# Cross-attention on eight cores: second batch's keys and values interleaved with the first batch's attention, one-bank natural scores, one order list for each engine

## What was changed

- The context, the key stack and their splits are laid out by batch, each padded to 376 tokens, where before the two batches stood side by side in 750 columns.
- Keys are taken in steps of one half (128 of the 256 key columns) in place of both halves. Values are made in four bank visits, two for each batch (chunks 0 and 1, then chunk 2), in place of three visits of two chunks. Many of the second batch's steps stand between natural scores and scores of the first batch.
- Natural scores take one bank a head, in turn in banks 2 and 3, and VectorE takes the maximum of one head at a time (64 reductions of 375 columns). Before, a step had two heads in two banks, four banks in all (32 reductions of 750 columns). The transposed maxima take a turn in the same two banks.
- Keys of batch 1 go to banks 0 and 1, as do its values and the output of batch 0; `FOLD_BANKS`, `XA_BANK` and `K_BANKS` are dealt anew.
- The LoRA of the output is made once for both batches (16 matmuls of 224 columns) in place of once for each (32 of 112 columns).
- The folds stand among the last query steps, and the query LoRA factors are loaded earlier.
- Each engine has a list of its own in place of the shared `ORDER`.

```diff
-K_BANKS = (6, 4, 5, 7)
-XA_BANK = 4
-FOLD_BANKS = (5, 7, 5, 7, 5, 7, 5, 7)
-V_BANKS = (3, 4, 5)
-NAT_BANKS = ((0, 1), (2, 3))
+INV_PARTS = 4
+XA_BANK = 7
+FOLD_BANKS = (5, 4)
+K_BANKS = (6, 7, 0, 1)
+V_VISITS = [(0, (0, 1), 5), (0, (2,), 4), (1, (0, 1), 0), (1, (2,), 1)]
+N_BANKS = (2, 3)
 S_BANKS = (7, 6)
...
-ORDER = attention_order()
...
+PE_ORDER = """
+q*56 xa fold*2 q*4 fold*2 q*3 fold q fold xab k*2 fold*2 k*5 v*7 k*4 v*3 k*11 v*3 k*4 v k v k v k v nat*2 k v nat v
+nat k nat v nat k nat v nat v*2 nat*2 v*2 nat*4 k nat*2 v*3 turn nat v nat v nat v nat v nat v nat v nat v nat
+score nat score nat v nat score*2 nat v nat score nat v nat score*2 nat pv turn nat score*2 nat v nat score v
+nat score nat v score nat v nat v nat score*2 nat v nat den v nat*2 pv score v score nat*2 v score v score pv
+score*2 nat v nat score pv nat turn score*2 nat*2 pv nat score nat o nat score*2 nat o nat score nat o nat score
+nat score den nat score nat o score nat score o score nat o score*2 pv score nat o*2 turn pv*3 o score*2 den
+score o score*2 o score o score*2 o*2 score*2 o*2 score*2 pv*2 den o pv o*7 oa o*2 oend o oend o*2 oend o*3 oend
+"""
...
+DVE_ORDER = """
+wql*2 xl0 wql*7 qabl wql*7 kvabl wql kva*2 xal kva*2 kvl*2 kva*2 kvl*2 kva*2 ql*4 kvl*4 kl*2 max*12 kl max*4 kl
+max*26 oabl inv max*2 inv max inv*2 max norm max*2 atl max*11 wol max*2 inv*3 max inv max norm max atl wol*3
+inv*4 norm atl inv*4 norm atl tol add*5
+"""
...
+SP_ORDER = """
+x*2 wq x*2 wq*3 x wq x wq*3 qab x*2 kvab wq*7 c wkv c*3 wkv c wkv*6 c*11 q_st*3 k_st*3 q_st k_st wo one wo k_st
+max k_st*3 wo oab max wo res wo max wo*3 max out*5
+"""
...
-            def natural(u, p):
-
+            def n_bank(u, i):
+
+                w = (HEADS + 1) * u + i
+                size = len(N_BANKS)
+                if w < size:
+                    pe.wait_ge(q_lo_set, N_BANKS[w] - Q_BANK + 1)
+                elif (w - size) % (HEADS + 1) == HEADS:
+                    pe.wait_ge(m_neg, (w - size) // (HEADS + 1) + 1)
+                else:
+                    pe.wait_ge(max_done, HEADS * ((w - size) // (HEADS + 1)) + (w - size) % (HEADS + 1) + 1)
+                return N_BANKS[w % size]
+
+            def natural(n):
+
+                u, i = n // HEADS, n % HEADS
                 h, b = UNITS[u]
-                n = PAIRS * u + p
...
-                cols, _ = nat_cols(b)
-                for e in range(2):
-                    j, r = (2 * p + e) // RH, (2 * p + e) % RH
-                    mm = pe.matmul(ps[0:NQ, NAT_BANKS[n % 2][e], 0:NTE], qst[0:STK, h * JH + j, r, b, :],
-                                   kst[0:STK, h * JH + j, cols], start=True, stop=True)
-                mm.then_inc(nat_done, 1)
+                j, r = i // RH, i % RH
+                if r == 0:
+                    pe.wait_ge(q_in[j], STACK_IN)
+                    pe.wait_ge(k_in[b][j], STACK_IN)
+                pe.matmul(ps[0:NQ, n_bank(u, i), 0:NTE], qst[0:STK, h * JH + j, r, b, :], kst[0:STK, b, h * JH + j, :],
+                          start=True, stop=True).then_inc(nat_done, 1)
...
-                dst = ps[0:LST, T_BANKS[b], 0:NQ]
+                dst = ps[0:LST, T_BANK, 0:ROWS]
                 for kk in range(KC):
-                    pe.matmul(dst, a_st[:, kk, :], at_hi[:, kk, b, :], start=(kk == 0), stop=False)
-                    mm = pe.matmul(dst, a_even[:, kk, :], at_lo[:, kk, b, :], start=False, stop=(kk == KC - 1))
+                    pe.matmul(dst, a_st[:, kk, :], at_hi[:, kk, :, :], start=(kk == 0), stop=False)
+                    mm = pe.matmul(dst, a_even[:, kk, :], at_lo[:, kk, :, :], start=False, stop=(kk == KC - 1))
                 mm.then_inc(ta_done, 1)
...
-                    bank = NAT_BANKS[n % 2][0]
-                    dve.tensor_reduce(maxima[:, u % 2, 2 * i:2 * i + 2], ps[0:NQ, bank:bank + 2, off:off + NT], AX.X,
-                                      ALU.max).then_inc(max_done, 1)
+                    bank = N_BANKS[((HEADS + 1) * u + i) % len(N_BANKS)]
+                    dve.tensor_reduce(maxima[:, u % 2, i:i + 1], ps[0:NQ, bank, 0:NT], AX.X, ALU.max).then_inc(max_done, 1)
```

More of the change, by code:

```diff
@@ L78 @@
 O_BANKS = ((0, 1), (2, 3))
[L79 to L124, removed]
@@ L127, in attention_order @@
[L127 to L166, removed]
@@ L169, with steps @@
-ORDER = attention_order()
+T_BANK = 4
+ACT_LOADS = 2
+def steps(order):
+    seen, out = {}, []
+    for word in order.split():
+        kind, _, count = word.partition("*")
+        for _ in range(int(count or 1)):
+            out.append((kind, seen.setdefault(kind, 0)))
+            seen[kind] += 1
+    return out
+PE_ORDER = """
+q*56 xa fold*2 q*4 fold*2 q*3 fold q fold xab k*2 fold*2 k*5 v*7 k*4 v*3 k*11 v*3 k*4 v k v k v nat*2 k v nat v
+nat k nat v nat k nat v nat v*2 nat*2 v*2 nat*4 k nat*2 v*3 turn nat v nat v nat v nat v nat v nat v nat v nat
@@ new lines @@
+inv*4 norm atl inv*4 norm atl tol add*5
+"""
+POOL_ORDER = """
+xl*7 bl cl*16 one wol*2 sum1*4 wol*2 sum1*2 sum2 sum1 sum2 sum1 sum2*2 sum1*3 sum2 sum1 sum2*3 sum1*4
+"""
+SP_ORDER = """
+x*2 wq x*2 wq*3 x wq x wq*3 qab x*2 kvab wq*7 c wkv c*3 wkv c wkv*6 c*11 q_st*3 k_st*3 q_st k_st wo one wo k_st
+max k_st*3 wo oab max wo res wo max wo*3 max out*5
+"""
+PE_STEPS = steps(PE_ORDER)
+ACT_STEPS = steps(ACT_ORDER)
+DVE_STEPS = steps(DVE_ORDER)
+POOL_STEPS = steps(POOL_ORDER)
+SP_STEPS = steps(SP_ORDER)
@@ L172, in build_program @@
+O_SEQ = list(range(2 * RH)) + [2 * k + m for m in range(2) for k in range(RH, KC)]
+ADD_LIST = [(b, m, c0, c1) for b in range(NB) for m in range(2) for c0, c1 in ADDS[b][m]]
 def build_program():
@@ L261, in build_program @@
         assert len(wq_hi) == QW
[L263 to L268, removed]
+        ct_hi, ct_raw, ct_lo, r_c = [], [], [], []
+        for b in range(NB):
+            r_c.append(at)
+            tile, at = place(f"ctx_hi{b}", [P, KC, NTE], F32R, at)
+            ct_hi.append(tile)
+            ct_raw.append(place(f"ctx_raw{b}", [P, KC, NTE], F32, at)[0])
+            tile, at = place(f"ctx_lo{b}", [P, KC, NTE], F32R, at)
+            ct_lo.append(tile)
         r_wk = at
@@ L276, in build_program @@
         wo_hi, wo_raw, wo_lo = [], [], []
-        for start in [r_wk, r_wkl] + [r_c + 2 * 4 * H * n for n in range(KC - WO_EARLY)]:
+        for start in (r_c[0], r_c[0] + 8 * H, r_wk, r_wkl, r_wk + 8 * H, r_wkl + 8 * H, r_c[1], r_c[1] + 8 * H):
             k = len(wo_hi)
@@ L384, in _ @@
         def _(sp):
[L385 to L396, removed]
-            for b, (c0, c1) in enumerate(K_COLS):
-                for k in range(KC):
-                    if b == 0:
-                        sp.dma_start(wkv_raw[:, :, k, :], wkv[k]).then_inc(wkv_in[k], 16)
-                    sp.dma_start(ct_raw[:, k, c0:c1], ctx_t[k, :, c0:c1]).then_inc(ctx_in[b][k], 16)
             def load_wo(k):
@@ new lines, in _ @@
+            for kind, n in SP_STEPS:
+                if kind == "x":
+                    sp.dma_start(x_raw[:, n, :], x_t[n]).then_inc(x_in[n], 16)
+                elif kind == "wq":
+                    i = n + ACT_LOADS
+                    w, c0, c1 = WQ_PIECES[i]
+                    sp.dma_start(wq_raw[w][:, c0:c1], wq[w % HALVES, w // HALVES, :, c0:c1]).then_inc(wq_in[i], 16)
+                elif kind == "kvab":
+                    sp.dma_start(bkv_raw[:, :], bkv).then_inc(kvab_in, 16)
+                    sp.dma_start(akv_raw[:, :], akv_t).then_inc(kvab_in, 16)
+                elif kind == "qab":
+                    sp.dma_start(a_raw[:, :, :], aq).then_inc(qab_in, 16)
+                    sp.dma_start(b_raw[:, :], bq).then_inc(qab_in, 16)
+                elif kind == "wkv":
+                    sp.dma_start(wkv_raw[:, :, n, :], wkv[n]).then_inc(wkv_in[n], 16)
+                elif kind == "c":
+                    b, k = n // KC, n % KC
+                    sp.dma_start(ct_raw[b][:, k, :], ctx_t[b, k]).then_inc(ctx_in[b][k], 16)
+                elif kind == "max":
+                    h, b = UNITS[n]
+                    sp.wait_ge(m_neg, n + 1)
@@ new lines, in _ @@
+            splits = 0
+            for kind, n in POOL_STEPS:
+                if kind == "xl":
+                    k = n + 1
+                    pool.wait_ge(x_hi_set, k + 1)
+                    pool.tensor_tensor(x_lo[:, k, :], x_raw[:, k, :], x_hi[:, k, :], ALU.subtract).then_inc(x_lo_set, 1)
+                elif kind == "bl":
+                    pool.wait_ge(x_lo_set, KC - 1)
+                    pool.wait_ge(qab_hi, 2)
+                    pool.tensor_tensor(b_st[2 * HD:3 * HD, :], b_raw[:, :], b_st[0:HD, :], ALU.subtract).then_inc(qab_lo, 1)
+                    pool.wait_ge(qab_lo, 2)
+                elif kind == "cl":
+                    b, k = n // KC, n % KC
+                    pool.wait_ge(ct_hi_set, n + 1)
+                    pool.tensor_tensor(ct_lo[b][:, k, :], ct_raw[b][:, k, :], ct_hi[b][:, k, :], ALU.subtract
+                                       ).then_inc(ct_lo_set, 1)
```

(112 more changed lines are left out.)

366 lines of the change are left out of this document (169 added, 197 removed).

## The computation

```python
def _lora_linear(x, W, A, B):
    return x @ W + SCALING * (x @ A @ B)          # R = 16, SCALING = 2
# x: (16, 112, 1024), ctx_4096: (16, 375, 1024), all float32
q = _lora_linear(hidden_states, Wq, Aq, Bq)       # 32 heads of 32
k = _lora_linear(traces, Wk, Ak, Bk)              # 8 key/value heads of 32
v = _lora_linear(traces, Wv, Av, Bv)
...
k = jnp.repeat(k, groups, axis=1)                 # groups = 4
v = jnp.repeat(v, groups, axis=1)
scores = jnp.einsum('bhqd,bhtd->bhqt', q, k) / jnp.sqrt(jnp.asarray(HD, q.dtype))
attn = jax.nn.softmax(scores, axis=-1)
context = jnp.einsum('bhqt,bhtd->bhqd', attn, v)
out = _lora_linear(context, Wo, Ao, Bo)
return hidden_states + out
```

## The kernel as it stood

| | |
|---|---|
| time, three runs | 151.07, 152.31, 161.06 us; median 152.31 us |
| span of the profiled execution, core 0 (the slowest) | 149.8 us |
| spans of the 8 cores | 145.7 to 149.8 us |
| PE busy | 138.5 us (92%) |
| VectorE (DVE) busy | 90.8 us (61%) |
| ScalarE (ACT) busy | 75.7 us (51%) |
| GpSimd (POOL) busy | 68.1 us (45%) |
| mean granted TensorE clock, die 0 and die 1 | 0.955 and 0.985 |

### Profiler output for the unedited kernel

How to read it: one execution, slowest core, us unless ns; L and a number is a source line. 1 busy time by engine, 2 the same in 40 slices (tenths; PEclk the granted TensorE clock), 3 DMA queues, 4 the chain that set the end, 5 groups by cost and what they waited for, 6 DMA issues and landing times.

```text
span 149.8 us, 3057 instructions; the slowest of 8 cores (145.7 to 149.8 us)
## 1 busy us (share of the span) xinstructions
PE 138.5 (92%) x868; PEld 109.9 (73%) x868; DVE 90.8 (61%) x115; ACT 75.7 (51%) x141; POOL 68.1 (45%) x62
## 2 busy tenths in 40 slices
PE   4989999995999999949999999989999999999991
PEld 4889999984999999949998854523567365547870
DVE  0265646549993005664797779886799954757012
ACT  3376569956938120200855787642778574401000
POOL 3042411595544970000003868899669996700000
PEclk9999888999998889996899999977999999999999
DMA  2889999999729987970265929998000000022012
GB/s 77 236 263 267 284 345 287 334 287 285 230 54 196 195 167 182 190 155 15 49 144 122 279 35 266 279 296 215 7 0 4 0 0 0 0 66 61 0 59 64
DMA packets 13630, 22.46 MB, mean 150 GB/s; under 512 B 1816, under 2 KB 9208, under 8 KB 13616
## 3 DMA queue, kind: packets, MB, share of 16 engines
q1 hardware_dynamic: 13328, 22.02, 55.8%
q10 hardware_dynamic: 288, 0.26, 0.5%
HBM read 16.24 MB, written 0.92 MB: 115 GB/s over the span
## 4 chain that ended last, share of the span: by engine, by line
PE 64%; SPq 11%; DVE 6%; DMA 6%; issue 5%; POOL 4%; ACT 1%; DVEq 0%; ACTq 0%
PE ps L512 12%; PE ps L514 12%; PE ps L513 12%; PE ps L608 7%; PE ps L661 7%; PE ps L648 6%; SPq L419 6%; SPq L410 4%; POOL prob_sum L504 4%; DMA wq_raw<-wq 3%; PE ps L680 3%; DMA k_stack<-k_stage_lo 3%; DVE wkv_lo L882 2%; DVE wkv_raw L877 2%; DVE q_stage_lo L911 1%
## 5 line engine op out<-in xcount | busy, mean ns | idle before, releaser
L951 DVE TENSOR_REDUCE maxima<-ps 112x2 f32<-112x750 f32 x32 | 29.3, 937 | 21.1 <-PE ps L608 20.8
L498 POOL TENSOR_TENSOR prob_sum<-probs 125x448 f32<-125x448 f32 x16 | 20.4, 1295 | 28.9 <-ACT probs L854 27.4
L854 ACT ACTIVATE probs<-ps 125x448 f32<-125x448 f32 x48 | 25.0, 542 | 14.1 <-PE ps L648 13.8
L608 PE MATMUL ps<-k_stack,q_stack 96*112 96x376 f32 x64 | 17.8, 360 | 2.8 <-DMA k_stack<-k_stage_lo 1.9
L480 POOL TENSOR_TENSOR ctx_lo<-ctx_raw,ctx_hi 128x376 fp32r<-128x376 f32 (+1 forms) x16 | 16.0, 1032 | 8.5 <-ACT ctx_hi L779 8.3
L512 PE MATMUL ps<-x_hi,wq_hi 128*128 128x224 f32 x64 | 18.7, 292 | 0.5 <-DVE wq_lo L905 0.5
L513 PE MATMUL ps<-x_lo,wq_hi 128*128 128x224 f32 x64 | 18.6, 291 | 0.0
L514 PE MATMUL ps<-x_hi,wq_lo 128*128 128x224 f32 x64 | 18.6, 291 | 0.0
L648 PE MATMUL ps<-q_stack,k_stack 97*125 97x448 f32 x48 | 17.8, 394 | 0.6 <-ACT probs L854 0.5
L905 DVE TENSOR_TENSOR wq_lo<-wq_raw,wq_hi 128x512 fp32r<-128x512 f32 (+1 forms) x17 | 11.6, 685 | 8.6 <-ACT wq_hi L769 8.4
L958 DVE RECIPROCAL inverse<-ps 128x112 f32<-128x112 f32 x16 | 12.1, 814 | 6.9 <-PE ps L680 6.9
(11 more groups left out here) (87 smaller groups left out, 289.9 us busy)
## 6 DMA issues: line engine op xcount, KB each, us to landing
wo_raw<-wo SPq DMA_DIRECT2D x8, 512.0 KB, 7.4
wq_raw<-wq SPq DMA_DIRECT2D x15, 256.0 KB, 7.9
wkv_raw<-wkv SPq DMA_DIRECT2D x8, 256.0 KB, 8.9
q_stack<-q_stage_hi SPq DMA_DIRECT2D x8, 224.0 KB, 3.4
ctx_raw<-ctx_t SPq DMA_DIRECT2D x8, 188.0 KB, 8.8
ctx_raw<-ctx_t SPq DMA_DIRECT2D x8, 187.0 KB, 8.7
x_raw<-x_t SPq DMA_DIRECT2D x8, 112.0 KB, 7.4
q_stack<-q_stage_lo SPq DMA_DIRECT2D x4, 224.0 KB, 3.8
```

The lines of the kernel that those rows point to most:

```text
L498: pool.tensor_tensor(prob_sum[:, j, :], probs[:, first % SLOTS, j, :], probs[:, (first + 1) % SLOTS, j, :], ALU.add).then_inc(sum_half, 1)
L608: mm = pe.matmul(ps[0:NQ, NAT_BANKS[n % 2][e], 0:NTE], qst[0:STK, h * JH + j, r, b, :], kst[0:STK, h * JH + j, cols], start=True, stop=True)
L854: act.activation(probs[:, n % SLOTS, j, :], ps[0:TR, S_BANKS[(NS * u + i) % 2], 0:QH], ACT.Exp, scale=SM).then_inc(exp_done, 1)
L951: dve.tensor_reduce(maxima[:, u % 2, 2 * i:2 * i + 2], ps[0:NQ, bank:bank + 2, off:off + NT], AX.X, ALU.max).then_inc(max_done, 1)
```

## Expected

TensorE was taken to bound the kernel, from 60 us on together with VectorE's maxima. The sum was 152.3 - 3 - 1 - 2 + 0.5 = 145.8 us; the forecast said 146.5 us, range 141.5 to 152.5 us.

## On the chip

The edit saved 3.2% of the run time.

The kernel took 147.12 us (median of 4 runs, 146.85 to 147.6) where the kernel before took 153.03 us beside it. The ratio is 0.9679 with a 95% interval of 0.9599 to 0.9758: 3.2% faster. A later run, beside other runs of the kernel before, gave 0.9694 (0.9625 to 0.9764). Ratios, mean clocks and spans of several executions leave out those in which one die ran slower at a lower clock or the time was over 1.5% above the kernel's fastest; medians in us are of all runs.

The account below looks back on a forecast made before the run.

Parts of the forecast that it names:

- 3 us of TensorE's 4.6 us of idle time come back: Query stage and waits: folds among query steps and second-batch work kept for waits return 3 of 4.6 us idle.
- the four stretches that were added up: TensorE's profile stretches before the change: idle 1.66, 0, 1.91 and 0.98 us, 4.6 us in all.
- The 1.9 us wait for the key stack: TensorE idle 1.91 us in one stretch, read as the key stack landing before the first natural scores.
- Natural scores begin some 2 us earlier, and 1 us of it reaches the end: Attention: scores begin before all keys are made; chain maxima, scores, probabilities starts 2 us earlier, half reaching the end.
- VectorE's idle time between 50 and 60 us: Before natural scores: VectorE worked only 1.88 us there, read as no natural score being there yet.
- The output LoRA made once saves 2 us: Output LoRA: 5.8 us of matmul time becomes about 3.6 us with 16 matmuls of 224 columns, about 2 us less.
- 64 single maxima cost 0.5 us: VectorE maxima: 64 single for 32 double, 32 us for 29.3 us; VectorE has room, so 0.5 us counted.
- an estimated 70 ns that does not shrink with the columns: VectorE maxima: estimated fixed part of each maximum, making a single one cost about 0.5 us.
- The rival, two banks that hold the natural scores up: Natural scores: matmuls wait for maxima two heads back, 0.1 us for 64 heads adds 6.4 us; slower overall 0.14.

## Review

### Why the prediction was right in its time and wrong in some of its steps

Predicted were 146.5 us (141.5 to 152.5) and a gain of over 2%; measured were 147.1 us and 3.2%. The main cause is the place of the folds. The eight matmuls that fold the LoRA of keys and values into their weights used to stand behind the queries, and VectorE, which adds them to the weights and then splits the weights and the queries, stood idle for them, 3.6 us or more on every core; among the last query steps they keep it fed, and TensorE, which waits for its sums and splits, waits less. Measured: with the query stage ordered as before the new kernel is at 0.9907 of the kernel before, with the folds moved back among the queries and the orders of ScalarE and VectorE to match at 0.9727, so 1.8 points of time or 2.7 us (1.9 us on cores at full clock). With the folds and the LoRA of the queries put back behind the queries and the new loads kept, the new kernel lost all of its gain (ratio 1.0023, 152.3 us). The order of VectorE's and ScalarE's own steps was not moved by itself.

Point by point:

- *3 us of TensorE's 4.6 us of idle time come back, from folds among the query steps and from work kept for the waits.* The mechanism was right for the folds, and the size close: 2.7 us. In the four stretches that were added up, 3.9 us came back (4.6 to 0.7 us), but 1.6 us of idle time came in ahead of them, in the first 25 us (2.5 to 4.1 us), where TensorE now waits for splits of freshly loaded inputs. The 1.9 us wait for the key stack was read as one before the first natural scores; it stands at 65 to 67 us, and the first natural score of that core ran at 56.4 us.
- *Natural scores begin some 2 us earlier, and 1 us of it reaches the end.* This step failed. I took VectorE's idle time between 50 and 60 us for a sign that no natural score was there. In the kernel before, the first natural score ran at 54.3 to 57.9 us over the cores; in the new one, where 12 of the second batch's 16 key steps stand ahead of them in place of half, it ran at 56.8 to 59.3 us. With only the attention part of the change the kernel is at 0.9899 (0.9825 to 0.9973): a gain of the size forecast, but not from an earlier start, since its first natural score ran at 58.1 us or later and its cores at full clock have 146.8 us, like the kernel before.
- *The output LoRA made once saves 2 us.* Right in kind, sized too high: matmul time fell from 5.8 to 3.4 us, but with 32 matmuls put back the kernel took 148.7 us in place of 147.1, by the ratios 1.0 us (0.9744 against 0.9679), and in the trace the matmuls stretch over 2.5 us in place of 1.5. Durations of pipelined matmuls overlap, so their sum overstates what is gained.
- *64 single maxima cost 0.5 us.* They cost VectorE 4.2 us more of work (33.5 against 29.3) at 541 ns each, where I had put about 0.5 us for one. That came from an estimated 70 ns that does not shrink with the columns, which no run shows; the two widths measured (541 and 937 ns) leave 145 ns. None of it shows in the time: the attention part that holds them is not slower. The rival, two banks that hold the natural scores up, did not come about: TensorE waits 0.4 us in all for a maximum, 0.7 us before.
- *What the prediction left out: the granted clock.* The kernel before runs at a mean of 0.985, the new one at 0.992, and in the two first profiles that looked like the whole gain. On cores at full clock the kernels differ by 2.7 us (146.8 and 144.1 us), between their slowest cores by 4.6 us (150.0 and 145.4 us). So 2.7 us are the schedule's, and the clock can have made at most the other 1.9 us, together with whatever else spreads the cores. The kernel before with 39 useless matmuls in its waits had a mean of 0.996 and took as long as without them (1.0004, 0.995 to 1.0059). As those matmuls cost 0.5 us at full clock, the clock that came back gave about half a microsecond, at most 1.3 us (0.5 us, and 0.5% of 152 us by the interval). In eight of its nine counted executions, though, the slowest core was still at 0.987 to 0.989, so the share of the clock stays open between these bounds.

That the sum came within 1.3 us is in part luck: the output LoRA was put 1 us too high, the maxima 0.5 us, the gain of the attention part came by another way than the one named, and the clock was left out.

Not settled: the parts don't add up to the point. On a core at full clock the way goes from 146.8 us (before) by the attention part (146.8), the merged output LoRA (145.8) and the query stage to 144.1 us; by the ratios it goes 0.9899, 0.9907, 0.9694, so that with the old query stage the LoRA shows nothing in the slowest core, where with the new one it shows 1.0 us. The intervals (0.7 and 0.5 points to either side) leave room for that 1.0 us.

### What to carry to other kernels

When the busiest engine makes small products for another engine to work up, put such products among long independent work, a few at a time, and move the loads only together with them: the early loads with the products still behind made the kernel slower by 1.2 points. The idle time of the other engine shows where such a place is, and the idle time of the busiest one what it is worth, added up over the whole way to the point where the two meet: here VectorE's idle time fell by 3.2 us, TensorE's between 25 and 42 us by 1.5 us, and 1.5 us was the lead behind it. And before a difference in the granted clock is taken for the cause, compare cores that had the full clock in both kernels, and put useless work into the waits of the slower one; then look at the clock of its slowest core, not only at the mean.

### What the runs showed of the hardware

TensorE's clock can fall after short waits that stand close together, and need not. In the new kernel with the loads, splits and folds ordered as before, core 1 (first rows) and core 3 (second rows) of one execution:

```profile
30.00:35.00 5.00, 4.27 (x33) 3.44 (x31) 2.43 (x4) 3.37 (x9) 4.80 (x5) 1.00 0.98 283
35.00:40.00 5.00, 4.07 (x14) 3.62 (x15) 4.71 (x9) 3.46 (x8) 2.66 (x3) 0.63 0.99 300
40.00:45.00 5.00, 5.00 (x23) 5.00 (x23) 4.97 (x9) 4.66 (x12) 2.30 (x3) 0.69 0.22 73
```

```profile
30.00:35.00 5.00, 4.58 (x35) 3.70 (x34) 2.12 (x4) 3.48 (x9) 4.80 (x5) 1.00 0.99 278
35.00:40.00 5.00, 3.76 (x22) 3.37 (x23) 4.94 (x9) 3.75 (x9) 2.97 (x3) 1.00 1.00 296
40.00:45.00 5.00, 4.24 (x31) 3.95 (x30) 4.96 (x9) 4.66 (x11) 2.26 (x2) 1.00 0.23 78
```

Core 1 was granted 0.63 and 0.69 of its clock, that is, it spent most of these 10 us at the lower of its two levels, 1.2 in place of 2.4 GHz, after TensorE had stood idle 0.7 of the 5 us before and 0.9 us more; core 3 stood idle 0.4, 1.2 and 0.8 us in the three stretches and kept its full clock. So the idle time of a stretch does not tell by itself whether the clock falls. Nor does every low clock follow a wait: core 0 of the kernel before was granted 0.81 from 47.5 to 55 us, with TensorE busy all the time from 40 to 60 us. Core 1 ran its first natural score at 61.1 us, core 3 at 59.4 us, and of these 1.7 us 0.9 reached the end (spans 147.6 and 146.7 us). The Trainium skill, "TensorE: Matmul & The Clock Gate", section "What's actually happening", says that the throttled state is the default and activity releases it; by that rule useless matmuls in the waits keep the clock up. The trace agrees: 0.996 with them, 0.985 without. What a dip costs at the end is not the same everywhere: 0.9 us here, where core 3 also had 0.8 us more of waits between 40 and 45 us, but 2.0 us between cores at 0.986 to 0.989 and cores at full clock in the kernel before with useless matmuls (149.3 and 147.3 us). What takes the loss up or lets it through was not followed.

A granted clock of 1.00 does not always mean full speed. On core 5 of the kernel after, query matmuls of 224 columns followed each other every 0.21 us until 17 us, on core 4 every 0.11 us from 7.5 us on, and the profile shows a granted clock of 1.00 for both. The pace of equal matmuls has to be looked at too.

VectorE's maximum over one head of 375 columns took 541 ns, over two heads 937 ns: 1.06 ns for a column (396 ns for 375), which leaves 145 ns for each instruction at either width. The Trainium skill, "VectorE: DVE Perf Modes", section "The TRN2 errata — SBUF-src ops pay a fixed extra latency per instruction", has for a float32 add the form (N+151)/0.96 ns. An estimate by it is 548 ns and 939 ns; the measured values agree within 1.3%, here for a reduction that reads PSUM.
